# Shared weights requested ahead of the zero filling, and a fifth shared tile inside attention instead of behind it

### What is the reference?

```python
x = x + conv_attention(group_norm(x), Wq, bq, Wk, bk, Wv, bv)       # 1x1 convs, sigmoid scores
t = to_tokens(x)                                                    # 4 x 256 tokens, D = 128
t = t + attention(layer_norm(t), qkv_w, qkv_b, o_w, o_b)            # 8 heads of 16
z = layer_norm(t)
# mixture of experts: E = 16, K = 4, H = 1365
gate = z @ gate_w + routing_bias
weights = softmax over the top 4 of gate, 0 elsewhere
out = swiglu(z, sw1, sw2, sw3)                                      # shared expert, every token
for e in range(E):
    out = out + swiglu(z, w1[e], w2[e], w3[e]) * weights[..., e:e+1]
# swiglu(x, w1, w2, w3): a = x @ w1; return a * sigmoid(a) * (x @ w2) @ w3
x = from_tokens(t + out)
```

### What does the change do?

The four loads of the shared weights (`sb1`, `sb2`, `sb3`) are issued ahead of the wait for the zeros and of the four large transfers that fill the DRAM table. The map of shared tiles in attention gains step 2, so tiles 0 to 4 are computed in steps 2 to 6, and their down products in steps 3 to 7. `BIG0` becomes 5 and `EARLY` stays 6: tile 5 alone follows attention, and tiles 6 and 7 stay behind the slots.

```diff
-    FFN_AT = {3: 0, 4: 1, 5: 2, 6: 3}
+    FFN_AT = {2: 0, 3: 1, 4: 2, 5: 3, 6: 4}
     BIG0 = len(FFN_AT)
-    EARLY = BIG0 + 2
+    EARLY = BIG0 + 1
...
             sp.wait_ge(s_wts, 16 * N_WTS)
 
+            sp.dma_start(sb1[:], sw1).then_inc(s_swl, 16)
+            sp.dma_start(sb2[:], sw2).then_inc(s_swl, 16)
+            sp.dma_start(sb3[:, 0:FULL, :], sw3[0:FULL * P, :].rearrange("(k p) d -> p k d", p=P)).then_inc(s_swl, 16)
+            sp.dma_start(sb3[0:HT, FULL, :], sw3[FULL * P:H, :]).then_inc(s_swl, 16)
             sp.wait_ge(g_zero, 1)
             for r0 in range(0, E * T, P * ZR):
                 r1 = min(r0 + P * ZR, E * T)
                 sp.dma_start(xs[r0:r1, :].rearrange("(p r) c -> p (r c)", p=P),
                              zeros[:, 0:(r1 - r0) // P * (C + 1)]).then_inc(s_zero, 16)
-            sp.dma_start(sb1[:], sw1).then_inc(s_swl, 16)
-            sp.dma_start(sb2[:], sw2).then_inc(s_swl, 16)
-            sp.dma_start(sb3[:, 0:FULL, :], sw3[0:FULL * P, :].rearrange("(k p) d -> p k d", p=P)).then_inc(s_swl, 16)
-            sp.dma_start(sb3[0:HT, FULL, :], sw3[FULL * P:H, :]).then_inc(s_swl, 16)
             for e in range(WBUFS):
                 load_expert(e, e)
```

### Where does the old version spend its time?

One profiled execution on the slowest core, in us unless ns is written; L12 is line 12 of the kernel. 1 busy time (PEld: TensorE's weight loads), 2 busy tenths in 40 slices (PEclk: granted clock), 3 DMA queues, 4 the chain that ended last, 5 costly groups with the idle time before them and its releaser, 6 DMA issues.

```text
span 516.4 us, 12397 instructions
## 1 busy us (share of the span) xinstructions
PE 470.4 (91%) x4463; PEld 447.4 (87%) x4464; DVE 204.7 (40%) x562; ACT 148.8 (29%) x335; POOL 110.3 (21%) x288
## 2 busy tenths in 40 slices
PE   4995776889986999999999999999999999999992
PEld 4884655778876899999999999999999999999990
DVE  2244654767764332332233223223322332332247
ACT  2524231333332422232223223222322332232221
POOL 5215033113333211121212111221211122121100
PEclk9998886999997999999999999999999999999996
DMA  4999900000000000513200059570005588000041
GB/s 144 409 373 355 293 23 22 6 17 23 22 17 28 26 17 17 166 32 128 71 20 15 20 173 303 173 230 20 15 20 173 183 258 270 15 15 20 11 169 41
DMA packets 43014, 55.96 MB, mean 108 GB/s; under 512 B 4419, under 2 KB 35934, under 8 KB 42478
## 3 DMA queue, kind: packets, MB, share of 16 engines
q1 hardware_dynamic: 40632, 50.82, 29.8%
q0 software_dynamic: 2336, 4.81, 2.9%
q10 hardware_dynamic: 22, 0.00, 0.0%
HBM read 41.84 MB, written 13.78 MB: 108 GB/s over the span
## 4 chain that ended last, share of the span: by engine, by line
PE 85%; DVE 10%; issue 2%; ACT 2%; DMA 1%; POOL 0%; SPq 0%; DVEq 0%
PE bank L1001 21%; PE lg L994 16%; PE lg L995 16%; PE bank L994 6%; PE bank L995 6%; PE bank L1094 2%; PE lg L1055 2%; PE lg L1075 2%; PE bank L1033 2%; DVE tok L861 2%; PE bank L1021 2%; PE bank L1022 1%; ACT PTs L490 1%; DMA wk_raw<-in_L_conv_Wk_dram 1%; DVE mx L693 1%
## 5 line engine op out<-in xcount | busy, mean ns | idle before, releaser
L994 PE MATMUL lg<-xT,wb 128*128 128x128 f32 x656 | 127.2, 276 | 0.4 <-ACT xT L555 0.4
L995 PE MATMUL lg<-xT,wb 128*128 128x128 f32 x656 | 126.8, 275 | 0.0
L514 ACT ACTIVATE silu<-lg 128x512 f32<-128x512 f32 x90 | 53.7, 597 | 226.5 <-PE lg L995 226.5
L766 DVE TENSOR_TENSOR hid<-silu,lg 128x512 f32<-128x512 f32 x90 | 61.8, 687 | 142.1 <-ACT silu L514 142.1
L1001 PE MATMUL bank<-wb,hid 128*128 128x128 f32 (+1 forms) x902 | 107.4, 275 | 0.0
L1001 PEld LDWEIGHTS bank<-wb,hid 128*128 128x128 f32 (+1 forms) x902 | 103.9, 192 | 0.0
L994 PEld LDWEIGHTS lg<-xT,wb 128*128 128x128 f32 x656 | 99.5, 192 | 0.9 <-ACT xT L555 0.6
L995 PEld LDWEIGHTS lg<-xT,wb 128*128 128x128 f32 x656 | 99.5, 192 | 0.0
L435 POOL DMA_INDIRECT results_by_token<-yout,row_u x41 | 40.1, 979 | 106.8 <-DVE yout L881 102.6
L994 PE MATMUL bank<-xT,wb 128*128 128x128 f32 (+1 forms) x246 | 47.4, 274 | 0.0
L995 PE MATMUL bank<-xT,wb 128*128 128x128 f32 (+1 forms) x246 | 47.4, 274 | 0.0
(11 more groups left out here) (200 smaller groups left out, 537.0 us busy)
## 6 DMA issues: line engine op xcount, KB each, us to landing
wb<-in_L_ffn_w_dram SPq DMA_DIRECT2D x32, 682.5 KB
wb<-in_L_ffn_w_dram SPq DMA_DIRECT2D x16, 640.0 KB
rows_by_expert<-zk SPq DMA_DIRECT2D x4, 2064.0 KB, 13.4
xin<-rows_by_expert SPq DMA_DIRECT2D x42, 64.5 KB, 1.8
zk<-results_by_token SPq DMA_DIRECT2D x2, 1024.0 KB, 6.8
sb<-in_L_ffn_sw_dram SPq DMA_DIRECT2D x2, 682.5 KB
wb<-in_L_ffn_w_dram SPq DMA_DIRECT2D x16, 42.5 KB
results_by_token<-yout,row_u POOLq DMA_INDIRECT x41, 2.4
```

What stands on the lines that cost most here:

```text
L514: return act.activation(silu[0:rows, chunks[0]:chunks[-1] + 1, :].rearrange("p k t -> p (k t)"), GA[k][0:rows, :], ACT.Silu)
L766: return dve.tensor_mul(hid[0:rows, lo:hi, :].rearrange("p k t -> p (k t)"), silu[0:rows, lo:hi, :].rearrange("p k t -> p (k t)"), GB[k][0 ...
L994: pe.matmul(GA[k][0:rows, at:at + P], u1[:, c0:c0 + rows], rhs, start=True, stop=True)
L995: ins = pe.matmul(GB[k][0:rows, at:at + P], u2[:, c0:c0 + rows], rhs, start=True, stop=True)
```

### What were the times without the change?

| what | value |
|---|---|
| time, median of 3 runs | 521.25 us (519.69 to 521.52) |
| the profiled execution: its own time, its span | 518.21 us, 516.4 us |
| PE busy | 470.4 us, 91% of the span |
| DVE, ACT, POOL busy | 204.7, 148.8, 110.3 us |
| PE's share of the chain that ended last | 85% |
| `xin` row load, issue to landing (median) | 1.8 us |
| down products of one shared tile (22 matmuls at full clock, from first start to last end) | 2.62 us |
| attention steps 0 to 7 start on PE at | 46.9, 56.7, 69.6, 82.2, 100.6, 118.5, 133.5, 148.5 us |
| last scatter issued by POOL | 172.5 us |

### What did the forecast say?

TensorE was taken to bound the kernel, with its number of products unchanged. Attention +1.9 us, returned tile time -2.3 and the slots' start +2.7 summed to +2.3, for 523.4 us, range 520.2 to 527.0.

### Faster or slower?

Change in run time: +0.5%.

The kernel after the change takes 523.51 us (median of 9 runs, 521.93 to 525.06) against 521.25 us for the kernel before (518.91 to 521.65). The ratio is 1.005, 95% interval 1.0032 to 1.0069: a little slower. Timed again on another occasion the ratio was 1.0061 (1.0037 to 1.0085).

What follows compares the result with a forecast made beforehand.

Steps and rivals of the forecast that it cites:

- Inside attention: Attention with the added shared tile: step 2 grows 4.3 us, step 3 shrinks 2.4, so attention ends some 1.9 us later.
- step 2: Second-numbered attention step, which gains the shared tile: about 16.9 us instead of 12.6, +4.3.
- step 3: Attention step that gains down products but regains full clock: 16.0 us instead of 18.4, -2.4.
- its own terms, 17.9 - 2.6 + 1.5: For step 2: a similar later step's 17.9 us, less 2.6 of down products, plus about 1.5 for low starting clock.
- The exposed row load: Behind attention: the row load moves with attention's end, so about 2.3 of the tile's 7.4 us come back; TensorE idles some 5.
- The slow start of the slots: First slot behind the idle gap: the clock falls, as after the last such gap (3.1 us lost); counted as 2.7 us.
- The sum: Whole kernel: +1.9 in attention, -2.3 from the removed tile, +2.7 at the slots' start, together +2.3 us.
- The reordering: Start of the kernel: earlier shared weights and later zeros both land before their readers, end no wait, and count 0.

### Why was the prediction right, and which of its terms were not?

**The main cause.** The change is slower (523.51 us against 521.25, and 523.58 against 520.32 when timed again) because the tile that it takes away behind attention was free there, and the place that it gives it in step 2 is not. Two runs show the halves. With the second tile behind attention left out altogether and attention untouched, 7.4 us of TensorE work less, the kernel took 520.63 us against 520.79 of the kernel before: nothing. With the fifth tile inside attention, and tile 5 computed twice so that there was work over the first row load again, it took 523.28 us against 520.79: 2.5 us (ratio 1.0047, 1.0031 to 1.0063), which is the whole cost inside its error.

**Inside attention: right in sum, with some luck in step 2.** The prediction said that step 2 would grow by 4.3 us (up products of one more tile), that step 3 would shrink by 2.4 (more products, but a full clock), and that attention would end 1.9 us later. Against a second trace of the kernel before (520.16 us), step 2 grew from 13.11 to 17.54, +4.4, and step 3 went from 18.30 to 15.91, -2.4: +2.0. Step 2 was forecast at 16.9 us (its own terms, 17.9 - 2.6 + 1.5, give 16.8), 0.6 too little, and was compared with the 12.59 us of the first trace, 0.5 less than in three others (13.11 to 13.22); the two errors nearly cancel. The reading that carried step 3 was its granted clock. It was 0.76 because TensorE stood waiting at the end of step 2; the windows view of the kernel before shows it (TensorE's busy time is the second figure, the clock the third from the end):

```profile
78.00:80.00 2.00, 0.49 (x2) 0.30 (x2) 1.90 (x11) 0.00 (x0) 0.00 (x0) 1.00 0.00 0
80.00:82.00 2.00, 0.79 (x4) 0.79 (x4) 1.28 (x8) 0.00 (x0) 0.57 (x1) 0.70 0.00 0
```

Only 0.49 of 2 us were busy ahead of the fall. With filler work in the gap it is 1.00, and the 2.6 us of added down products disappear in what the clock gives back. The Trainium skill, TensorE: Matmul & The Clock Gate, section "HAM oscillation — how this bites in real kernels", describes this: idle time re-throttles the engine, and the work behind it pays. The traces here agree: 0.76 and 0.77 without the filler in step 2, 1.00 with it.

**A term left out: the end of attention.** The prediction let everything behind step 3 move along unchanged, at no cost. From the start of step 7, the last of attention, to the first row load it is 28.3 us instead of 27.5 to 27.7 (30.0 in one execution in which the last scatter landed late). The amount of work is the same, but the clock is lower: 0.86 instead of 0.97 in step 7, and 0.74 instead of 0.77 beside the shared tile that follows. In all four traces with the old attention TensorE stood at 1.2 GHz for 6.8 us of this stretch, in all seven with the new one for 10.2. The idle time around the fall is the same in both (0.60 and then 0.20 of 2 us busy, from 6 to 10 us after the start of step 7), but the clock fell 8.5 to 8.7 us after that start instead of 10.6 to 10.8. This costs another 0.7 us. How a tile moved into step 2 brings on the earlier fall five steps later is not shown. The Trainium skill, TensorE: Matmul & The Clock Gate, section "Part 1: The HAM clock gate (the "warmup" mystery)", says that the window over which activity is watched is free-running and does not reset when a kernel starts. Steps 0 and 1 are in line with it: they took 22.65 us in one execution of the kernel before and 24.41 in another. The shift in step 7 does not follow from it, as it came out alike in every execution of a kind.

**The exposed row load: right.** The prediction said that 2.3 of the tile's 7.4 us come back, since the first row load hangs on the scatters, which hang on attention's end. The rows are transposed 1.9 to 2.15 us after their request instead of 4.4 to 4.55: 2.4 us come back.

**The slow start of the slots: right in size, only in part in cause.** The prediction charged 2.7 us to a clock that falls in the idle gap. The first slot takes 2.9 us more (11.4 instead of 8.47 from transpose to result). With 20 matmuls laid into the gap the clock stayed up, and it took 9.45. So 2.0 us are the clock. The other 1.0 us stays at full clock, and goes away when TensorE still has work queued at the moment the rows come (0.05 us from the copied rows to the first product with such work, 0.9 to 1.1 without). The likely reason is that the instructions that enter the loop over experts and slots are run through while the queued products still execute, and are otherwise waited for; ScalarE, too, stands still for 0.95 us between its copy of the rows and its first instruction in the loop. What is done in that time no trace shows, and it was not tried by itself.

**The sum.** Predicted +1.9 - 2.3 + 2.7 = +2.3. The traces give +2.0 + 0.7 - 2.4 + 2.9 = +3.2, and the medians 2.3 in one timing, 3.3 and 3.1 in the two others (523.58 - 520.32 for the change, 523.47 - 520.36 for the kernel with the tile moved and the order of the transfers as before). The forecast was 0.9 us short, mostly by the end of attention. That the time itself, 523.4 us, came within 0.2 us of the measured one is partly luck: the kernel before had its highest median, 521.25 us, in the timing that the forecast was built on, against 520.3 to 520.8 in three others (and 521.25 + 2.3 is 523.55). The measured ratio, 1.005 with an interval of 1.0032 to 1.0069, lies across the border between the two outcomes to which the prediction gave 0.51 (within half a per cent) and 0.42 (slower).

**The reordering: right.** Counted as 0. With the order of the transfers changed and the tile left where it was, the kernel took 520.31 us against 520.36.

**A side effect that cost nothing measurable.** The prediction did not see that the table of `Silu` would be loaded in each slot: 42 loads of 1283 ns where there were 2, 53.9 us of ScalarE time. ScalarE waited 226.5 us for the up products before, and waits 159.8 now; the load runs inside that wait. The slots take 299.33 us from first to last result in both traces, and a slot 7.47 us. The Trainium skill, ScalarE: Activation LUTs, section "What ACT_TABLE_LOAD costs", has the same 1283 ns for the instruction.

**What stays open.** Filling the idle gap with extra matmuls gave 519.8 us in its best execution and 527.1 in its worst, and hardly a better median than the change (523.09 against 523.58 us). In the one long execution traced (526.87 us), the last scatter landed after 4.03 us instead of 2.27, so TensorE idled all the same and the clock fell. Why it landed late is not known, nor whether it does so in every long execution. In the kernel before, the rows wait for TensorE (transposed 4.4 to 4.55 us after their request, where 1.9 is enough), so a landing late by 1.8 us should pass unseen there; no trace has one.

### What carries over to other kernels?

Before moving work out of a place, ask what that place waits for behind it. Here a 7.4 us tile could be deleted without changing the time, because it stood over a chain of scatters, a row load, and TensorE's clock; its removal exposed a wait behind which the lost clock and the slower start took back what it saved. Work laid into a busy stage costs less than its length where the stage has idle time and a low clock (7.4 us cost 2.0 in steps 2 and 3, and 0.7 more in step 7 and behind it), but "less" was still more than the nothing that it cost before. And where the clock falls and rises at other moments from one execution to the next, compare several traces of the same kernel before a stage's difference is read as the change's: two traces of the kernel before differ by 1.8 us in two untouched steps.

### What did the hardware show that was not expected?

- Entering the slots' loop right behind a wait for a load, with no products queued, cost 1.0 us beyond the wait, at full clock (9.45 and 9.44 us to the first result in two traces, against 8.47).
- A slot's loop absorbed a table load of 1283 ns in each of its 41 passes with no change in its period of 7.47 us.
- The landing of the last of four indirect scatters was 2.27 us in one execution (2.27 to 2.32 in six traces without work over the row load or with the extra matmuls) and 4.03 in another of the same kernel, which turned a filled gap into an idle one: 12.27 instead of 9.45 us for the first slot.
- The same untouched steps 0 and 1 took 22.65 and 24.41 us in two executions of one kernel, at granted clocks of 0.84 and 0.87 in the one and 0.75 and 0.68 in the other.
- With the same idle time around it, the clock fell 8.5 to 8.7 us after the start of step 7 in seven traces and 10.6 to 10.8 in four; what set the two kinds apart was a tile moved five steps earlier.
